# An adaptive-norm layer with a routed expert network: loads and weight splits of the setup reordered, and the last GELU of a row put ahead of the parts of S

### What is the reference?

```python
mod = (silu(c) @ wmod).reshape(32, 6, 1, -1)
sa, ca, ga, sb, cb, gb = (mod[:, n] for n in range(6))      # ga, gb: size at least 0.25
h = layernorm(x) * (1 + ca) + sa
S = scan(s = a * s + (1 - a) * h_t), a = sigmoid(decay_logit)
x = x + ga * (S @ W.T + b + conv5(h) + conv_b)
h = layernorm(x) * (1 + cb) + sb
sel = argmax(gelu(h[:, -1] @ Wp1 + bp1) @ Wp2 + bp2)        # one expert for each row
g = gelu(h @ W1[sel] + b1[sel])
x = x + gb * (h + 0.3 * ((g @ W2[sel] + b2[sel]) @ Wo + bo))
```

### What was edited?

In the setup, SyncE waits for the six pieces of wmod before it issues the loads of W2, W, Wo and W1, and it takes the first two loads of W2 over from ScalarE's queue. Each third of the modulations waits for its own pieces, their transposes stand ahead of W's, the first scan stands ahead of the other small work on VectorE, and ScalarE runs one GELU early. The splits of W1 are spread anew over the slots -3 to -1; those of experts 6 and 7 stand ahead of S of row 2. In each row, ScalarE does the last GELU and its cast between the two casts of S, and GpSimd the last low part of g ahead of both low parts of S.

```diff
@@ SyncE
             load_x(0)
+            for n in range(NMOD):
+                sp.wait_ge(s_wmod[n], 16 * DC)
+            load_w2(0)
             sp.dma_start(w_nat, W...).then_inc(s_w, 16)
             sp.dma_start(wo[:, :, :], Wo...).then_inc(s_wo, 16)
             load_w1(0)
+            load_w2(1)
             load_w1(1)
...
+            sp.wait_ge(s_modT, 1)
+            load_w1(2)
+            load_x(2)
             sp.wait_ge(s_vec_cols, 1)
             sp.dma_start(up_table...).then_inc(s_params, 16)
-
-            sp.wait_ge(s_modT, 1)
-            load_w1(2)
             load_w1(3)
-            load_x(2)
+            split_out(0)
+            load_w1(4)
+            split_out(1)
+            split_out(2)
             sp.wait_ge(s_beta3, DC)
             sp.dma_start(up_table...).then_inc(s_params, 16)
-            load_w1(4)
-            split_out(0)
-            split_out(1)
-            load_w1(5)
-            split_out(2)
-            load_w1(6)
-            split_out(3)
 
             sp.wait_ge(s_w2T_mm, 4)
             load_x(3)
+            load_w1(5)
+            split_out(3)
+            load_w1(6)
+            split_out(4)
             load_w1(7)
-            for e in range(4, E):
+            for e in range(5, E):
                 split_out(e)
@@ GpSimd, slot(i)
                 if i == -3:
                     w1_lo(0)
-                    w1_lo(1)
+                if i == -1:
+                    w1_lo(5)
...
                 if i == -2:
-                    w1_lo(4)
-                    w1_lo(5)
+                    w1_lo(3)
                 if row(i + 4):
                     norm1(i + 4)
+                if i == -1:
+                    w1_lo(6)
+                    w1_lo(7)
                 if row(i):
                     g_low(i, 2)
+                    g_low(i, 3)
                 if row(i + 3):
                     s_low(i + 3, 0)
-                if row(i):
-                    g_low(i, 3)
-                if row(i + 3):
                     s_low(i + 3, 1)
                 if i == -3:
+                    w1_lo(1)
                     w1_lo(2)
-                    w1_lo(3)
                 if i == -2:
-                    w1_lo(6)
-                if i == -1:
-                    w1_lo(7)
+                    w1_lo(4)
@@ ScalarE
-            load_w2(0)
-            load_w2(1)
...
+            act.wait_ge(s_keep, 1)
+            nc.scalar.activation(nav[:, :], keep[:, 0:1], ACT.Gelu)
+            def s_high(r, c):
+                wait(act, mix_done, DC * r)
+                act.wait_ge(S_ready, DC * r + c + 1)
+                nc.scalar.copy(S_hi[:, c], S[:, c]).then_inc(S_hi_ready, 1)
@@ ScalarE, slot(i)
                 if i == -3:
-                    w1_hi(0)
                     for n in range(NMOD):
                         act.wait_ge(s_mod_mm, n + 1)
                         nc.scalar.copy(mod_rows[n], ...).then_inc(s_mod_rows, 1)
                     load_w2(2)
-                    w1_hi(1)
                     w2T_copy(0)
-                    act.wait_ge(s_wT, 1)
-                    act.wait_ge(s_fresh, 1)
-                    for c in range(DC):
-                        nc.scalar.activation(mixT[:, c], Y[0][:, c * D:(c + 1) * D], ACT.Copy,
-                                             scale=fresh[:, c:c + 1]).then_inc(s_mixT, 1)
+                    w1_hi(0)
                 mix_experts = experts_at(i, "mix")
                 for e in mix_experts[:1]:
                     expert(e)
                 if i == -2:
-                    w1_hi(4)
+                    w1_hi(3)
+                if i == -1:
                     w1_hi(5)
-                if i == -1:
-                    w1_hi(7)
...
                 for e in experts_at(i, "t3"):
                     expert(e)
+                if i == -1:
+                    w1_hi(6)
+                    w1_hi(7)
...
                 if row(i):
                     g_high(i, 2)
+                if i == -3:
+                    w2T_copy(1)
+                    act.wait_ge(s_wT, 1)
+                    act.wait_ge(s_fresh, 1)
+                    for c in range(DC):
+                        nc.scalar.activation(mixT[:, c], Y[0][:, c * D:(c + 1) * D], ACT.Copy,
+                                             scale=fresh[:, c:c + 1]).then_inc(s_mixT, 1)
                 if row(i + 3):
-                    r = i + 3
-                    wait(act, mix_done, DC * r)
-                    for c in range(DC):
-                        act.wait_ge(S_ready, DC * r + c + 1)
-                        nc.scalar.copy(S_hi[:, c], S[:, c]).then_inc(S_hi_ready, 1)
-                if i == -2:
-                    w1_hi(6)
-                for e in experts_at(i, "t1"):
-                    expert(e)
-                    if i == -3:
-                        w1_hi(e + 2)
+                    s_high(i + 3, 0)
+                if row(i):
+                    gelu(i, 3)
+                    g_high(i, 3)
+                if row(i + 3):
+                    s_high(i + 3, 1)
+                if i == -3:
+                    down_high(0)
+                    w1_hi(1)
+                    expert(1)
+                    w1_hi(2)
+                else:
+                    for e in experts_at(i, "t1"):
+                        expert(e)
                 if i == -2:
                     gate1(i + 2)
-                if row(i):
-                    gelu(i, 3)
-                    g_high(i, 3)
+                    w1_hi(4)
+                if row(i):
@@ VectorE, slot(i)
                 if i == -3:
                     mods_setup()
+                    scan(0)
+                    dve.wait_ge(s_mixT, DC)
+                    nc.vector.tensor_copy(mix_w[:, 0], mixT).then_inc(s_mix_w, 1)
+                    dve.wait_ge(s_mix_w, 1)
+                    nc.vector.tensor_tensor(mix_w[:, 1], mixT, mix_w[:, 0].bitcast(f32), ALU.subtract).then_inc(s_mix_w, 1)
                     dve.wait_ge(s_betaT, 1)
...
-                    dve.wait_ge(s_mixT, DC)
-                    nc.vector.tensor_copy(mix_w[:, 0], mixT).then_inc(s_mix_w, 1)
-                    dve.wait_ge(s_mix_w, 1)
-                    nc.vector.tensor_tensor(mix_w[:, 1], mixT, mix_w[:, 0].bitcast(f32), ALU.subtract).then_inc(s_mix_w, 1)
-                if row(i + 3):
+                if row(i + 3) and i > -3:
                     scan(i + 3)
@@ TensorE
-            pe.wait_ge(s_wmod, 16 * DC * NMOD)
             for n in range(NMOD):
+                pe.wait_ge(s_wmod[n], 16 * DC)
...
             w2_transposes(0)
+            for m in range(6 * DC):
+                n, at = m * P // 512, m * P % 512
+                pe.wait_ge(s_mod_rows, n + 1)
+                ins = nc.tensor.transpose(Q[1][:, m * B:(m + 1) * B], mod_rows[n][:, at:at + P], ident[0:B, 0:B])
+            ins.then_inc(s_modT, 1)
             pe.wait_ge(s_w, 16)
...
             ins.then_inc(s_wT, 1)
-            for m in range(6 * DC):
-                n, at = m * P // 512, m * P % 512
-                pe.wait_ge(s_mod_rows, n + 1)
-                ins = nc.tensor.transpose(Q[1][:, m * B:(m + 1) * B], mod_rows[n][:, at:at + P], ident[0:B, 0:B])
-            ins.then_inc(s_modT, 1)
-            pe.wait_ge(s_wo, 16)
...
+            def betas():
+                pe.wait_ge(s_wo, 16)
...
                     to_channels(r, xn1, xn1_ready, t1_done)
+                    if r == 0:
+                        betas()
```

More of the change, by code:

```diff
@@ L182, in adaln_attention_ffn_kernel @@
         s_wo = sem("s_wo")
-        s_wmod = sem("s_wmod")
+        s_wmod = [sem(f"s_wmod{n}") for n in range(NMOD)]
         s_small = sem("s_small")
@@ L201, in adaln_attention_ffn_kernel @@
         s_modT = sem("s_modT")
+        s_mods1 = sem("s_mods1")
         s_mods = sem("s_mods")
@@ L303, in load_x, with load_w2 @@
                 sp.dma_start(xr[:, r % NX], tok(x[r])).then_inc(x_loaded[r % NX], 16)
+            def load_w2(e):
+                sp.dma_start(w2_nat(e), W2[e].rearrange("(c p) d -> p c d", p=P)).then_inc(s_w2[W2_AT[e]], 16)
             def load_w1(e):
@@ L489, in _ @@
                 for c in range(DC):
-                    act.dma_start(wmod_sb[c][n], wmod[c * P:(c + 1) * P, n * 512:(n + 1) * 512]).then_inc(s_wmod, 16)
-            load_w2(0)
-            load_w2(1)
+                    act.dma_start(wmod_sb[c][n], wmod[c * P:(c + 1) * P, n * 512:(n + 1) * 512]).then_inc(s_wmod[n], 16)
             act.wait_ge(s_cT, 1)
@@ L520, in w2T_copy, with down_high @@
                     load_w2(nxt[0])
-            def expert(e):
-                if e + 1 < E:
-                    w2T_copy(e + 1)
+            def down_high(e):
                 for k in range(2):
@@ L528, in expert @@
                                          scale=OUT_SCALE).then_inc(s_down_hi, 1)
+            def expert(e):
+                if e + 1 < E:
+                    w2T_copy(e + 1)
+                down_high(e)
+            def s_high(r, c):
+                wait(act, mix_done, DC * r)
```

(46 more changed lines are left out.)

### What does the profiler show before the change?

The page is one execution under the profiler, slowest core; times in us unless marked ns, Lnnn a source line. Parts: engine busy times, 40 slices in busy tenths (PEclk is TensorE's granted clock), DMA queues, the critical chain, the costliest instruction groups (busy, mean ns, idle before and its releaser), DMA issues.

```text
span 729.5 us, 11394 instructions
## 1 busy us (share of the span) xinstructions
PE 666.3 (91%) x3431; PEld 516.4 (71%) x3431; DVE 603.6 (83%) x1350; ACT 569.8 (78%) x978; POOL 467.3 (64%) x432
## 2 busy tenths in 40 slices
PE   4777839999999999999999999999999999999986
PEld 1666627777777777777777777777777777777764
DVE  1577656999999999999999999999999999997721
ACT  3556828888888888888888889888888888888663
POOL 2552417777666667676777766666667767776542
PEclk9997969999999999999999999999999999999999
DMA  9968073555444545545455544545555455544451
GB/s 295 306 213 293 7 223 117 174 172 157 136 152 154 161 168 174 164 155 173 153 168 174 166 143 138 172 141 165 174 172 153 168 161 158 173 145 134 130 171 59
DMA packets 55457, 120.60 MB, mean 165 GB/s; under 512 B 5643, under 2 KB 43364, under 8 KB 46180
## 3 DMA queue, kind: packets, MB, share of 16 engines
q1 hardware_dynamic: 50260, 114.07, 49.5%
q10 hardware_dynamic: 5136, 5.80, 2.5%
HBM read 61.12 MB, written 25.19 MB: 118 GB/s over the span
## 4 chain that ended last, share of the span: by engine, by line
DVE 45%; POOL 19%; PE 17%; issue 10%; DMA 5%; ACT 3%; ACTq 0%; POOLq 0%; DVEq 0%; SPq 0%
DVE Y L731 26%; POOL g_lo L424 9%; DVE st L681 5%; DVE xr L780 4%; POOL rstd L410 4%; POOL S_lo L432 4%; PE Q L933 3%; DVE nm L688 3%; POOL nmr L412 2%; PE Q L880 2%; DMA xr<-in_L_ffn_W_dram 2%; DVE rT L769 2%; PE Y L897 2%; PE Y L893 2%; DVE mv L685 2%
## 5 line engine op out<-in xcount | busy, mean ns | idle before, releaser
L424 POOL TENSOR_TENSOR g_lo<-g,g_hi 128x512 fp32r<-128x512 f32 x128 | 191.9, 1499 | 177.0 <-ACT g_hi L541 171.7
L731 DVE SCALAR_TENSOR_TENSOR Y<-h,taps,Y 128x512 f32<-128x512 f32 x320 | 222.7, 750 | 4.6 <-PE Y L897 0.2
L534 ACT ACTIVATE g<-U,up_w 128x512 f32<-128x512 f32 x128 | 88.5, 691 | 40.6 <-PE U L915 37.7
L913 PE MATMUL U<-hid_hi,up_w 128*128 128x512 f32 x256 | 107.5, 420 | 13.6 <-DMA up_w<-up_table 13.6
L928 PE MATMUL Q<-g_hi,down_w 128*128 128x512 f32 x256 | 112.8, 441 | 2.3
L502 ACT ACTIVATE S<-xr,nmr,rstd 128x256 f32<-128x256 f32 x128 | 66.7, 593 | 50.5 <-POOL S_lo L432 43.9
L914 PE MATMUL U<-hid_hi,up_w 128*128 128x512 f32 x256 | 101.5, 397 | 0.0
L915 PE MATMUL U<-hid_lo,up_w 128*128 128x512 f32 x256 | 101.5, 396 | 0.0
L929 PE MATMUL Q<-g_hi,down_w 128*128 128x512 f32 x256 | 101.0, 394 | 0.0
L933 PE MATMUL Q<-g_lo,down_w 128*128 128x512 f32 x256 | 87.1, 421 | 14.9 <-POOL g_lo L424 14.9
L432 POOL TENSOR_TENSOR S_lo<-S,S_hi 128x512 fp32r<-128x512 f32 x64 | 82.2, 1286 | 5.0 <-ACT S_hi L642 5.0
(11 more groups left out here) (128 smaller groups left out, 1341.5 us busy)
## 6 DMA issues: line engine op xcount, KB each, us to landing
up_w<-up_table SPq DMA_DIRECT2D x32, 1027.0 KB, 6.7
down_w<-down_tab SPq DMA_DIRECT2D x32, 1024.0 KB, 8.6
xr<-in_L_attn_x_dram SPq DMA_DIRECT2D x32, 512.0 KB, 3.5
out_dram<-xr SPq DMA_DIRECT2D x64, 256.0 KB, 2.3
xr<-in_L_ffn_W_dram ACTq DMA_DIRECT2D x8, 512.0 KB, 8.9
w_raw<-in_L_ffn_W_dram SPq DMA_DIRECT2D x7, 512.0 KB, 6.5
up_table<-down_w SPq DMA_DIRECT2D x2, 1024.0 KB, 11.6
up_table<-up_w SPq DMA_DIRECT2D x2, 1024.0 KB, 8.1
```

Source lines behind the costliest of these rows:

```text
L424: nc.gpsimd.tensor_tensor(g_lo[:, f], g[:, f % 2], g_hi[:, f].bitcast(f32), ALU.subtract).then_inc(g_lo_ready, 1)
L534: nc.scalar.activation(g[:, f % 2], U[f % 2][:, :], ACT.Gelu, bias=up_w[:, i % 2, U_B1 + f:U_B1 + f + 1].bitcast(f32)).then_inc(gelu_out, 1)
L731: ins = nc.vector.scalar_tensor_tensor(out=Y[c][:, :], in0=h[:, c, k:k + T], scalar=taps[:, c, k:k + 1], in1=Y[c][:, :], op0=ALU.mult, op1 ...
L913: mm(U[f % 2][:, :], up_w[:, par, UP + w:UP + w + P], hid_hi[:, par, c], start=(c == 0), stop=False)
```

### What were the times without the change?

| what | value |
|---|---|
| time, median of 3 runs | 730.27 us (730.19 to 731.02) |
| the profiled execution's own time | 731.28 us |
| its span in the trace | 729.5 us |
| busy: PE, DVE, ACT, POOL | 666.3, 603.6, 569.8, 467.3 us |
| DVE busy from 0 to 104 us, from 124 to 710 us | 60.88, 530.65 us |
| DMA rate from 0 to 104 us, from 124 to 710 us | 226, 158 GB/s |

### What happened to the run time?

Change in run time: -2.7%.

The changed kernel took 710.4 us, the median of 4 runs (709.19 to 712.1), against 730.45 us for the kernel before beside it: the ratio is 0.9726, with a 95% interval from 0.9703 to 0.9749. That is 20 us less; the prediction was 716.5, with a range of 706 to 727. The profiled execution took 709.73 us, its span is 707.8 us; that of the kernel before is 729.5 us, so the two profiles lie 21.7 us apart, somewhat more than the medians.

A forecast was written before the change was run, and what follows sets the result against it. The prediction took VectorE, with its wait of rT, to bound the steady rows, and the last W1 split, its store and the first weight load to bound the setup. 730.3 - 8 (rows) - 6 (setup) = 716.3; predicted 716.5 us, range 706 to 727.

The forecast's parts named there:

- the last low part of g, put ahead, ends VectorE's wait for the last down product: Steady rows: the product starts about 1.28 us earlier, so rT's wait of 0.6 us a slot (12.4 us in 21 slots) goes.
- half of it comes back as a wait for the mix product: Steady rows: second S_lo still ends near 359.1, so the convolution comes 0.3 us earlier, not 0.6; about 8 us over 29 slots.
- VectorE is the fullest engine in the rows: Steady rows, about 29 slots of some 19.7 us: VectorE is fullest, its one repeated wait at the slot's start being rT.
- the last split, put behind expert 6 instead of behind S, ends near 84 instead of 90: Setup's end: last W1 split may end near 84, not 90; two stores together give some back; setup counted at 6 us.
- expert 6 stays near 79.5 us and the earlier modulations and scan gain only a little: Setup: ScalarE is through with expert 6 near 79.5; earlier modulations and scan gain a little more, within the setup's 6 us.
- The way to the other side, GpSimd slower against VectorE in the new order: Rows: second S_lo ends 0.5 us later, 29 slots lose 14.5 us, time 739 us; chance of slower 0.06.

### Why was the prediction right in its direction and low in its size?

The main cause of the measured outcome, 20 us less, is two-fold. The setup ends 12.9 us earlier: TensorE's first product with the weights fetched for row 0 starts at 90.74 instead of 103.66 us. Of this, 4.9 us come from the first scan, which stands ahead on VectorE; 3.6 from a shorter way from that scan to expert 6 (the seventh of the setup's eight products W2 Wo), mostly by the new places of the setup's other work; 5.0 from the last split of W1 (its cut into a high and a low part), which no longer stands behind the low parts of S of row 2; and a slower store with the fetch gives 0.5 back. The rows, from that product to the end, take 8.8 us less, since GpSimd makes the last low part of g before those of S.

- **That the last low part of g, put ahead, ends VectorE's wait for the last down product: right.** That wait was 12.4 us in the steady rows and is gone. With GpSimd's order alone put back, the wait returned (15.4 us), the steady slot, in which the pipeline advances by one row, went from 19.39 to 19.72 us, and the kernel took 720.7 us.
- **That half of it comes back as a wait for the mix product (S times W), so that a slot gains 0.3 us and the rows about 8: right as a mechanism, and in the sum partly by luck.** The second low part of S ends where GpSimd's unbroken work ends, and the convolution now waits for the product with it. Over 25 slots two thirds came back rather than half (10.7 us of idle time went ahead of rT, the sum of a row's last down product and its gated input; 7.2 came ahead of the convolution). That alone is 0.14 us a slot; VectorE's own operations took 3.3 us less, 0.13 a slot, which was not foreseen. These slots went from 492.15 to 484.86 us, 0.29 each; the rows together gained 8.8 us, and the order of the rows alone, in the kernel before, measured 721.9 us, a ratio of 0.9873.
- **That VectorE is the fullest engine in the rows: not so by busy time.** Over these slots of the kernel before TensorE was busy for 478.1 us and VectorE for 460.8. The reading that counted was VectorE's wait, and that one held.
- **That the last split, put behind expert 6 instead of behind S, ends near 84 instead of 90, with a little lost to two stores running together: right as a mechanism.** Counted from expert 6, the split ends 5.0 us earlier rather than 6, and store and fetch gave 0.5 back. With this one split behind S again the kernel took 714.6 us.
- **That expert 6 stays near 79.5 us and the earlier modulations and scan gain only a little: wrong, and this is the term that was mis-sized.** The setup was put at 6 us and measured 12.9. The output of expert 6 was copied at 70.71 instead of 79.16, 8.45 us earlier. The prediction read the end of the chain of the setup and held its start fixed; but the first mix product waits for the first scan, the convolution for the mix, and the slots of rows 0 to 2 with the experts between them for the convolution, so a scan that starts 4.9 us earlier moves all of it. With the scan alone put back (at 29.49 us, later than its old 27.29) expert 6 was at 78.81 and the kernel took 716.8 us.
- **The other 3.6 us of the 8.45 were no term of the prediction at all.** From the scan to expert 6 the setup took 51.9 us before and 48.3 after. With the scan alone put back it took 49.3, and with scan and modulations both put back 48.9 (expert 6 at 77.69, the kernel 717.3 us). So 2.5 to 3.0 us of it do not hang on the scan: they stay with the new places of the casts, splits, loads and stores, which these two kernels keep.
- **Of scan and modulations, the scan counts.** With the modulations put back, wmod not loaded alone, and the scan left ahead, the kernel took 709.8 us, no more than the full change. In the full change SyncE's wait for the last piece of wmod ended at 10.05 us, and with the loads shared the modulations' products, which then waited for the last piece, still began at 10.04. The modulations did begin 1.3 us earlier in the full change, but lost that to a split on GpSimd, so the scan gained nothing by it.
- **The way to the other side, GpSimd slower against VectorE in the new order: did not come.** The slot's low parts of g and S took 5.94 us together before and 5.96 after (353.17 to 359.11, and 355.80 to 361.76).

What stays open is which of the new places shortens the way from the scan to expert 6. The traces show steps of it: TensorE's wait for the output of row 0's convolution is 8.5 us in both kernels with the old places and 6.7 in all six with the new ones, and a cast of W1 of 1.04 us no longer stands ahead of an expert's copy on ScalarE. No run took these places apart.

### What carries over to other kernels?

When a change acts at both ends of a chain, follow the chain from its start: an operation that starts earlier at the head moves all that waits for it, and it adds to what is gained at the tail. When a wait on an in-order engine is taken away, look at once for the next thing that the waiting engine needs from the same helper engine; here two thirds of the freed wait came back one operation later. When one part of a bundle is put back, compare not only the time but also the length of the way behind it: here the scan did not explain all, as the way from it to expert 6 stayed 2.5 to 3.0 us shorter with the scan put back. And try the parts alone: the one in front, wmod loaded alone and the modulations earlier, was worth nothing.

### What did the runs show of the hardware?

A small operation of VectorE can be held for the whole length of one of GpSimd. In the changed kernel the pair of operations that combines gate_sign and gate_size, the last step but one of the modulations, took 2.41 us beside a split on GpSimd, shown here:

```profile
19.52 2.37 POOL L427 TENSOR_TENSOR hid_hi<-w_raw,hid_hi 128x1024 fp32r<-128x1024 f32 x1 [5.52 <-ACT hid_hi L517]
```

The pair ends at 22.11, 0.2 us after the split's end at 21.89. In all four kernels whose trace has this split beside the pair, the pair took 2.39 to 2.48 us; in the four where the split had ended before, as with the modulations put back, it took 0.36. So the modulations' lead of 1.3 us was lost at once. The Trainium skill, "SBUF — State Buffer", section "Summary: rules for kernel authors", says that where a VectorE instruction has two inputs in SBUF and a GpSimd instruction reads SBUF, the one that comes second is blocked until the first has finished; the trace agrees with its 2.41 against 0.36 us. The rows show the other way round: in the kernel before, a low part of g on GpSimd that began at 353.17, during the scan on VectorE (351.95 to 354.29), took 2.21 us, and the next one, beside no scan, 1.28.
